# Third propagation of a two-layer graph network: 16 tiles gathered ahead of three late chunks' messages

## The chip, the cores and the metric

The kernel runs on one core of a Trainium2 chip. The metric is the device time of one launch in microseconds (us), as the median of several runs. TensorE (PE) multiplies matrices, VectorE (DVE), ScalarE (ACT) and GpSimd (POOL) work on elements, SyncE (SP) only issues DMAs. Engines run by themselves and meet at semaphores. An edge's row is fetched by an indirect DMA that GpSimd issues; every other DMA comes from SyncE.

## The reference

Two residual layers on 3125 nodes of 256 features with 50,000 edges that are sorted by destination. The first layer propagates twice with edge weights; the second runs a small network on each edge's source row, chosen by the edge's relation (0 or 1), sums by destination and puts the sum through gates and three dense layers.

```python
h = jnp.maximum(_layernorm(x, axis=-1), 0.0)
x = x + _L0_gnn_ref(h, edge_weight, L0_gnn_W1, L0_gnn_W2, src, dst)   # twice: segment_sum((h @ W)[src] * weight, dst)
h = jnp.maximum(_layernorm(x, axis=-1), 0.0)
S = h[src]
msgs = jnp.where((rel == r)[:, None], edge_nn(S, W_rel[r], b_rel[r]), msgs)   # r = 0, 1; edge_nn: relu twice
agg = jax.ops.segment_sum(msgs, dst, num_segments=n_nodes)
gates = agg @ W_ih.T + b_ih + b_hh            # then sigmoid(o) * tanh(sigmoid(i) * tanh(g)), three dense layers
x = x + (relu(relu(hn @ W1.T + b1) @ W2.T + b2) @ W3.T + b3)
```

## The kernel before

Nodes are cut into 25 chunks of 128, edges into 392 tiles of 128, four tiles making a quad. The kernel makes three propagations, each over all edges: the first on the table of normed rows (`table_hidden`), the second on `table_mid`, the third on `table_messages`, where the edge network's result stands for every node and both relations (it is computed by node, since it depends on source and relation alone).

**Two ways for an edge.** The first part of the tiles is gathered: GpSimd issues one indirect DMA a tile (`gather_quad`, L651) into one of four slots of `rows`, which hold a quad each. TensorE multiplies the quad by a selection matrix (`multiply_quad`, L1444, into `quad_ps`), ScalarE copies it (L1193), TensorE spreads it over a window of nodes (`sum_unit`, L1457) and VectorE adds it to `acc` (L895), once for a unit of two quads. GpSimd may fill a slot again once the quad that lay in it is multiplied, so it runs at most four quads ahead. 59 quads are gathered in each of the first two propagations, 83 in the third. The last tiles are built instead: for each, VectorE makes two operands (L1015 or L1020, and L1023), TensorE multiplies them (`build_tile`, L1671), and VectorE adds the result to a block of weights `parts[0]` or `parts[1]` (L1034). When a group of 24 or 30 tiles stands in a block, TensorE multiplies all chunks' rows, held in `front` or `back`, by it (`group_steps`, L1705: 50 products into `dense_ps`), and VectorE adds them (`group_add`, L1052). In the third propagation two groups are built for either relation, since `front` holds the messages of one relation at a time; `load_messages` (L543) brings them.

**Order.** All engines walk through the same slots, one a quad, and tables of numbers say what lies in which slot: `BUILDS` (propagation, first slot, slots, group, relation, place), `PRODUCTS`, `CLEARS` (ScalarE zeroes a block in five pieces, L1181) and `STARTS` (the slot from which a chunk or, in the third propagation, a pair of chunks goes through its dense stages, one stage a slot and five in all). Thirteen of the third propagation's first 30 built tiles lie before its slot 0. `ORDER[1]`, the order of the chunks in the second propagation, ends with the chunks 15, 12, 13 and 14; `last_chunks` does the end of 13 and all of 14 after the last slot. The last chunk's buffers (`rel_sum[1]` and others) lie in `rows`.

**Between propagations** GpSimd waits for the whole table:

```python
                if p == 2:
                    pool.wait_ge(messages_stored, 16 * CHUNKS)
```

**At the start** VectorE takes statistics of x in five groups of chunks, ScalarE norms them (L1175), and of each group VectorE norms `SHARES[g]` chunks itself (L702, L705). VectorE then runs the checks on the edges' order (L724 to L793): the flags are summed (L1432) and read by every engine in `path`; zero lets it take the fast path, all that is described here. GpSimd issues its first gather when it has read the flag and the five stores of `table_hidden` have landed. SyncE issues the loads of the weights (L500) when they have landed too.

## Time and profile before

| | us |
|---|---|
| median of three runs | 1116.14 (1114.08 to 1118.44) |
| the profiled execution's own time | 1118.58 |
| its span | 1116.8 |
| PE busy | 930.7 (83%) |
| POOL busy | 782.6 (70%) |
| DVE busy | 510.1 (46%) |
| ACT busy | 266.6 (24%) |

The slots of a propagation are counted from 0. GpSimd's busy time is its issuing of gathers, 804 in all. The first propagation's gathers begin at 30.14 us, the second's at 342.04, the third's at 664.60. A group of rows gives the engine, the line, the operation, the tiles (out<-in) and, in brackets, how long the engine was idle before it and which event ended that. A matmul of 32-bit floats stands as two instructions (so x8 is a quad of four).

### The profile page before, as it was taken

The page shows a single profiled execution, that of the slowest core. Times are in us where ns is not written, and L with a number is a line of the kernel's source. Part 1 is how long each engine was busy: PE and PEld are TensorE (multiplying, and loading weights), DVE is VectorE, ACT ScalarE, POOL GpSimd, SP SyncE. Part 2 cuts the span into 40 slices and gives each one's busy share as a digit, 9 for nine tenths or more (in the row PEclk, how much of TensorE's full clock was granted, in tenths as well). Part 3 has the DMA queues.
Part 4 walks back from the last instruction along what each step waited for, and adds up shares of the span by engine and source line. Part 5 has one row for each costly group of instructions (what it writes and reads, how often), then busy time and mean ns, then how long its engine had stood idle before and what let it go on. Part 6 is the DMA issues. An engine that isn't in the chain of part 4 may idle for free.

```text
span 1116.8 us, 16051 instructions
## 1 busy us (share of the span) xinstructions
PE 930.7 (83%) x5434; PEld 687.8 (62%) x5434; DVE 510.1 (46%) x1632; ACT 266.6 (24%) x601; POOL 782.6 (70%) x822
## 2 busy tenths in 40 slices
PE   0769899899997999999998887897897499967666
PEld 0447677677675677888887553575565267645444
DVE  7847567677611222232332348653455355212221
ACT  6212131221011122333334630022113011111223
POOL 3777777777765777777776717777777777777770
PEclk9989999999998999999999989999999689998999
DMA  8563746644336745767444435333333733333340
GB/s 273 173 207 111 218 126 196 213 118 114 114 105 214 204 117 156 220 204 211 146 121 116 128 101 179 104 103 115 112 110 105 227 100 114 114 114 102 115 121 31
DMA packets 96734, 161.13 MB, mean 144 GB/s; under 512 B 15431, under 2 KB 70406, under 8 KB 96519
## 3 DMA queue, kind: packets, MB, share of 16 engines
q0 software_dynamic: 38592, 105.43, 32.4%
q1 hardware_dynamic: 58055, 54.60, 15.8%
q8 instruction: 47, 0.77, 0.3%
q14 instruction: 40, 0.33, 0.1%
HBM read 132.84 MB, written 27.14 MB: 143 GB/s over the span
## 4 chain that ended last, share of the span: by engine, by line
PE 76%; DVE 10%; issue 10%; ACT 2%; DVEq 1%; DMA 0%; ACTq 0%
PE dense_ps L1705 29%; PE build_ps L1671 13%; PE quad_ps L1444 9%; PE window_ps L1457 4%; PE ps_a L1507 2%; DVE part L1034 2%; PE ps_c L1541 2%; PE ps_b L1557 2%; PE ps_a L1557 2%; PE ps_c L1557 2%; PE ps_a L1541 2%; PE ps_c L1530 2%; PE ps_a L1567 2%; PE ps_b L1530 2%; DVE keyed L1023 1%
## 5 line engine op out<-in xcount | busy, mean ns | idle before, releaser
L651 POOL DMA_INDIRECT rows<-table_messages,msg_idx x332 | 321.6, 969 | 124.8 <-issue 99.3
L651 POOL DMA_INDIRECT rows<-table_hidden,src_idx x236 | 227.5, 964 | 86.0 <-issue 85.1
L651 POOL DMA_INDIRECT rows<-table_mid,src_idx x236 | 224.2, 950 | 89.2 <-issue 68.2
L1705 PE MATMUL dense_ps<-part,front 128*128 128x256 f32 (+1 forms) x1000 | 228.0, 375 | 7.5 <-issue 7.5
L1034 DVE TENSOR_TENSOR part<-build_ps,part 128x300 f32 x276 | 128.6, 466 | 193.1 <-PE build_ps L1671 170.5
L1671 PE MATMUL build_ps<-keyed,lo_hot 128*128 128x300 f32 x552 | 196.5, 463 | 18.6 <-DVE part L1034 10.7
L1705 PEld LDWEIGHTS dense_ps<-part,front 128*128 128x128 f32 x1000 | 187.3, 194 | 37.8 <-issue 19.0
L1444 PE MATMUL quad_ps<-rows,sel 128*32 128x256 f32 x1608 | 136.7, 408 | 85.5 <-issue 64.0
L895 DVE TENSOR_TENSOR acc<-window_ps,acc 128x192 f32 x102 | 35.9, 352 | 327.9 <-PE window_ps L1457 327.5
L1671 PEld LDWEIGHTS build_ps<-keyed,lo_hot 128*128 128x128 f32 x552 | 100.4, 202 | 79.7 <-issue 39.3
L1193 ACT ACTIVATE spread_rows<-quad_ps 128x256 f32<-128x256 f32 x102 | 39.1, 383 | 396.9 <-PE quad_ps L1444 376.0
L1705 PE MATMUL dense_ps<-part,back 128*128 128x216 f32 (+1 forms) x600 | 126.0, 359 | 3.3 <-DVE acc L1052 3.3
L1705 PEld LDWEIGHTS dense_ps<-part,back 128*128 128x128 f32 x600 | 111.8, 192 | 16.1 <-issue 5.0
L1444 PEld LDWEIGHTS quad_ps<-rows,sel 128*32 128x32 f32 x1608 | 34.6, 109 | 139.1 <-issue 108.3
L1457 PEld LDWEIGHTS window_ps<-spread,spread_rows 128*128 128x128 f32 (+1 forms) x408 | 62.0, 195 | 15.0 <-ACT spread_rows L1193 6.3
L1181 ACT ACTIVATE part<-zeros 128x1280 f32<-128x1280 f32 x50 | 62.1, 1268 | 26.7 <-PE dense_ps L1705 26.7
L1457 PE MATMUL window_ps<-spread,spread_rows 128*128 128x96 f32 (+1 forms) x408 | 61.2, 273 | 2.6 <-ACT spread_rows L1193 2.5
L1023 DVE TENSOR_SCALAR keyed<-row_f,key 128x300 f32<-128x300 f32 x156 | 60.8, 390 | 0.0
L1015 DVE TENSOR_SCALAR lo_hot<-row_f,lo_f,weight 128x128 f32<-128x128 f32 x156 | 55.7, 357 | 0.0
L1023 DVE TENSOR_SCALAR keyed<-row_f,key_rel 128x300 f32<-128x300 f32 x120 | 47.4, 395 | 0.0
L874 DVE TENSOR_TENSOR sel<-row_f,dst_off 128x256 f32<-128x256 f32 x102 | 42.3, 415 | 3.2 <-issue 3.0
L1274 ACT ACTIVATE out_rows<-rel_sum 128x256 f32<-128x256 f32 (+1 forms) x48 | 19.8, 417 | 82.2 <-DVE rel_sum L926 80.0
(213 smaller groups left out, 889.0 us busy)
## 6 DMA issues: line engine op xcount, KB each, us to landing
kept_parts<-part SPq DMA_DIRECT2D x4, 2700.0 KB, 12.5
part<-kept_parts SPq DMA_DIRECT2D x20, 540.0 KB, 6.7
front<-table_messages SPq DMA_DIRECT2D x2, 3072.0 KB
table_messages<-out_rows SPq DMA_DIRECT2D x23, 256.0 KB
rows<-table_messages,msg_idx POOLq DMA_INDIRECT x332
rows<-table_hidden,src_idx POOLq DMA_INDIRECT x236
rows<-table_mid,src_idx POOLq DMA_INDIRECT x236
front<-x SPq DMA_DIRECT2D x5, 640.0 KB, 7.6
```

What stands on the lines that cost most here:

```text
L651: pool.indirect_dma_start(rows[:, slot, s, :], None, table[p][:, :], bass.IndirectOffsetOnAxis(ap=index, axis=0))\
L1015: nc.vector.tensor_scalar(lo_hot[:, j % AHEAD, :], row_f[:, 0:P], lo_f[:, t:t + 1], weight[:, t + FIRST_BUILT:t + FIRST_BUILT + 1], ALU.is ...
L1023: nc.vector.tensor_scalar(keyed[:, j % AHEAD, :, :].rearrange("p c n -> p (c n)"), row_f[:, :], own_key, None, ALU.is_equal).then_inc(oper ...
L1034: nc.vector.tensor_tensor(window, build_ps[j % 2][:, 0:CHUNKS * NARROW] .rearrange("p (c n) -> p c n", n=NARROW), window, ALU.add)\
L1181: nc.scalar.activation(parts[place][:, piece * PIECE:(piece + 1) * PIECE, :], zeros[:].rearrange("p k n -> p (k n)").unsqueeze(1) .to_broa ...
L1444: last = nc.tensor.matmul(quad_ps[place * SPAN:(place + 1) * SPAN, 0:D], sel[:, unit % 2 * BLOCK + t % BLOCK, :], rows[:, own % SLOTS, s, ...
L1457: last = nc.tensor.matmul(window_ps[:, k * WIDE:(k + 1) * WIDE], spread_rows[0:n, own % 2, k * P:(k + 1) * P], spread[0:n, own % 2, :], st ...
L1530: last = nc.tensor.matmul(ps[:, j * P:j * P + m], w_rel[:, r, k, j * P:(j + 1) * P], hidden_t[v][:, k, 0:m], start=(k == 0), stop=(k == K ...
L1541: last = nc.tensor.matmul(cols, rel1_t[v][:, r, k, 0:m], w_rel[:, r, k, :], start=(k == 0), stop=(k == K - 1))
L1557: last = nc.tensor.matmul(ps[:, j * 2 * P:j * 2 * P + m].rearrange("p (c n) -> p c n", n=P), w_ih[:, k, col:col + P], pair_sums(c, k), sta ...
L1671: nc.tensor.matmul(build_ps[j % 2][:, 0:CHUNKS * NARROW], lo_hot[:, j % AHEAD, :], keyed[:, j % AHEAD, :, :], start=True, stop=True).then_ ...
L1705: last = nc.tensor.matmul(dense_ps[:, k * WINDOW:k * WINDOW + w], table_rows[:, c, k * P:(k + 1) * P], parts[own.place][:, c, 0:w], start= ...
```

## The change

**Late chunks.** The chunks 12, 13 and 14 are called late. `table_messages` is cut in an early part (22 chunks) and a late part (3). Third-propagation gathers of the first four quads (16 tiles) read the early part, and GpSimd waits for 22 chunks' stores ahead of them; ahead of quad 4 it waits for the late stores. The indices of the 16 tiles' edges whose source is late are set to 0 and their weight in `known` is zeroed; these edges are built instead. A new build of 16 narrow tiles (72 columns, slots 0 to 4) goes to `late_part`, a corner of `parts[0]`, and in slot 5 `late_product` multiplies it by the late messages (12 matmuls of 160 columns) and `late_add` adds it to `acc`. ScalarE writes late messages into `front` (relation 0) and `late_rows` (relation 1) and not into `out_rows`. The last chunk's buffers now lie in `keyed` and `lo_hot`, so `rows` is free for gathers. The load of relation 0's messages is issued ahead of the last three chunks' stores.

**Third propagation's tables.** Builds and products of the two groups and relations move; no tile is built before slot 0; each product takes 13 slots and not 14 or 15; two clears move from the second propagation's last slots to slots 10 to 13, and others to 25 to 27 and 38 to 40. Pairs start one slot earlier (slots 9, 17, ... , 65, 69, 73, 77, 81), the last one after the last slot as before. VectorE makes the selection matrix of a propagation's first unit ahead of its wait for cleared sums.

**Checks.** ScalarE copies the tiles' first destinations to SBUF, GpSimd makes the offsets and the checks (34 instructions after `steps`), TensorE sums eight terms, VectorE takes their largest value (`excess_sum`) and casts it. `spread_keys` lies ahead of the flag, `split_sources` ahead of the branch. `SHARES` is (0, 0, 0, 0, 2). The load of `seq_i` moves ahead of three loads of x. `message_arrays` grows from 4 instructions to 11, and `late_keys` adds 15 small ones.

```diff
-SHARES = (1, 1, 1, 2, 2)
+SHARES = (0, 0, 0, 0, 2)
...
+LATE_FIRST, LATE_CHUNKS, EARLY_QUADS = 12, 3, 4
+LATE_END = LATE_FIRST + LATE_CHUNKS
+LATE_TILES = EARLY_QUADS * QUAD
+LATE_WINDOW = 160
+LATE_GROUP, LATE_PLACE = GROUPS_BUILT, PARTS
...
-          Building(2, -4, 9, 4, 0, 1), Building(2, 5, 12, 5, 0, 0), Building(2, 23, 15, 4, 1, 1),
-          Building(2, 38, 14, 5, 1, 0))
+          Building(2, 0, 5, LATE_GROUP, None, LATE_PLACE),
+          Building(2, 5, 10, 4, 0, 1), Building(2, 15, 12, 5, 0, 0), Building(2, 29, 13, 4, 1, 1),
+          Building(2, 42, 13, 5, 1, 0))
...
-CLEARS = (None, (0, 3, 3), (0, 12, 4), (0, 21, 4), (0, 30, 4), (0, 39, 4), (1, 43, 5), (1, 51, 5), (2, 21, 2),
-          (2, 36, 2))
+CLEARS = (None, (0, 3, 3), (0, 12, 4), (0, 21, 4), (0, 30, 4), (0, 39, 4), (1, 50, 2), (1, 43, 5), (2, 10, 4),
+          (2, 25, 3), (2, 38, 3))
...
-            Product(2, 6, 15, 1, 6), Product(2, 21, 15, 0, 7), Product(2, 41, 14, 1, 8), Product(2, 55, 14, 0, 9))
+            Product(2, 15, 13, 1, 7), Product(2, 28, 13, 0, 8), Product(2, 43, 13, 1, 9), Product(2, 56, 13, 0, 10))
...
-STARTS = ({4 * c + 6: c for c in range(14)}, {4 * c + 6: c for c in range(14)}, {4 * c + 10: c for c in range(0, 18, 2)})
+STARTS = ({4 * c + 6: c for c in range(14)}, {4 * c + 6: c for c in range(14)}, {4 * c + 9: c for c in range(0, 18, 2)})
...
-STARTS[2].update({70: 22, 78: 18, 82: 19, 88: 20})
+STARTS[2].update({69: 22, 77: 18, 81: 19, 88: 20})
...
+        early_messages = table[2][0:REL * EARLY_NODES, :]
+        late_messages = table[2][REL * EARLY_NODES:REL * N_NODES, :]
...
-            rel_sum = [sb("rel_sum", [P, REL, D]), spare(10, REL)]
-            hidden = [sb("hidden", [P, D]), rows[:, 3, 0, :]]
-            hidden_t = [sb("hidden_t", [P, K, P]), spare(13).rearrange("p a (k n) -> p (a k) n", k=K)]
-            rel1_t = [sb("rel1_t", [P, REL, K, P]), spare(14, REL).rearrange("p r (k n) -> p r k n", k=K)]
+            rel_sum = [sb("rel_sum", [P, REL, D])]
+            hidden = [sb("hidden", [P, D])]
+            hidden_t = [sb("hidden_t", [P, K, P])]
+            rel1_t = [sb("rel1_t", [P, REL, K, P])]
...
+        rel_sum.append(lo_hot[:].rearrange("p a n -> p (a n)").rearrange("p (r f) -> p r f", r=REL))
+        rel1_t.append(free[:, 0:REL * D].rearrange("p (r k n) -> p r k n", r=REL, k=K))
+        hidden.append(free[:, REL * D:3 * D])
+        hidden_t.append(free[:, 3 * D:4 * D].rearrange("p (k n) -> p k n", k=K))
...
+                if is_late(c):
+                    a = (c - LATE_FIRST) * P
+                    for r in range(REL):
+                        sp.dma_start(late_messages[r * LATE_CHUNKS * P + a:r * LATE_CHUNKS * P + a + P, :]
+                                     .rearrange("p (k n) -> p k n", k=K), late_messages_of(c, r)).then_inc(late_stored, 16)
+                else:
+                    a = (c if c < LATE_FIRST else c - LATE_CHUNKS) * P
+                    sp.dma_start(early_messages.rearrange("(r n) f -> n r f", r=REL)[a:a + rows_of(c), :, :],
+                                 out_rows[lane(n)][0:rows_of(c), :, :]).then_inc(messages_stored, 16)
...
-                a, last = r * N_NODES, CHUNKS - 1
-                sp.dma_start(front[:, 0:last, :], table[2][a:a + last * P, :].rearrange("(c p) f -> p c f", p=P))\
+                a, b, last = r * EARLY_NODES, r * EARLY_NODES + LATE_FIRST * P, CHUNKS - 1
+                sp.dma_start(front[:, 0:LATE_FIRST, :], early_messages[a:b, :].rearrange("(c p) f -> p c f", p=P))\
...
+                c = b + (last - LATE_END) * P
+                sp.dma_start(front[:, LATE_END:last, :], early_messages[b:c, :].rearrange("(c p) f -> p c f", p=P))\
                     .then_inc(messages_loaded[r], 16)
+                sp.dma_start(front[0:LAST_ROWS, last, :], early_messages[c:c + LAST_ROWS, :])\
+                    .then_inc(messages_loaded[r], 16)
+                if r == 1:
+                    sp.dma_start(front[:, LATE_FIRST:LATE_END, :], late_messages[LATE_CHUNKS * P:REL * LATE_CHUNKS * P, :]
+                                 .rearrange("(c p) f -> p c f", p=P)).then_inc(messages_loaded[r], 16)
...
+            pool.wait_ge(starts_copied, 1)
+            nc.gpsimd.tensor_copy(unit_gap[:, :], place_starts[:, :, 0]).then_inc(check_step, 1)
...
                 if p == 2:
-                    pool.wait_ge(messages_stored, 16 * CHUNKS)
+                    pool.wait_ge(messages_stored, 16 * (CHUNKS - LATE_CHUNKS))
+
+            def late_complete():
+                pool.wait_ge(late_stored, 16 * REL * LATE_CHUNKS)
...
+                source = early_messages if p == 2 and q < EARLY_QUADS else table[p]
                 for s, (t, _, _, _) in enumerate(tiles_of(p, q)):
                     index = (msg_idx if p == 2 else src_idx)[:, t:t + 1]
-                    pool.indirect_dma_start(rows[:, slot, s, :], None, table[p][:, :],
+                    pool.indirect_dma_start(rows[:, slot, s, :], None, source[:, :],
                                             bass.IndirectOffsetOnAxis(ap=index, axis=0))\
...
+            spread_keys()
+            dve.wait_ge(disorder_summed, 1)
+            nc.vector.tensor_reduce(excess_sum[:, :], ps_b[0][:, 0:TILES], AX_X, ALU.max).then_inc(flags_ready, 1)
+            dve.wait_ge(flags_ready, 1)
+            nc.vector.tensor_copy(disorder[:, :], excess_sum[:, :]).then_inc(path_ready, 1)
...
+            def late_add():
+
+                _, first = nc.values_load_multi_w_load_instructions(
+                    dst_i[0:1, 0:1], engines=[dve.engine], min_val=0,
+                    max_val=N_NODES - 1, skip_runtime_bounds_check_because="destinations are nodes")
+                dve.wait_ge(late_applied, 1)
+                dve.wait_ge(added, FIRST_UNIT[2] + (LATE_SLOT + 1) // 2)
+                window = acc[:, :, bass.ds(first[0], LATE_WINDOW)]
+                nc.vector.tensor_tensor(window, dense_ps[:, :].rearrange("p (k n) -> p k n", k=K)[:, :, 0:LATE_WINDOW],
+                                        window, ALU.add).then_inc(late_added, 1)
+                dve.wait_ge(late_added, 1)
...
             with dve.If(disordered == 0):
                 for p in range(PROPS):
                     if p == 0:
-                        spread_keys()
                         build_block(0, 0)
-                        split_sources()
                         for j in range(AHEAD):
...
                             build_steps(p, q)
+                        build_block(p, 0)
                         dve.wait_ge(acc_cleared, CHUNKS * p)
-                        build_block(p, 0)
...
+                        if BUILDS[u].group == LATE_GROUP:
+                            act.wait_ge(piece_applied, PIECES * FIRST_THIRD)
+                            nc.scalar.activation(late_piece(piece), zeros[:].rearrange("p k n -> p (k n)")[:, 0:LATE_WINDOW]
+                                                 .unsqueeze(1).to_broadcast([P, late_piece(piece).shape[1], LATE_WINDOW]),
+                                                 ACT.Copy).then_inc(group_cleared, 1)
+                            continue
+                        if u == LATE_BUILD + 2:
+                            act.wait_ge(late_applied, 1)
+                            act.wait_ge(late_stored, 16 * REL * LATE_CHUNKS)
...
+                if is_late(c):
+                    if order is ORDER[1]:
+                        act.wait_ge(piece_applied, PIECES * FIRST_THIRD)
+                elif stored_before(order, n) > 0:
+                    act.wait_ge(messages_stored, stored_before(order, n) * 16)
...
+            pe.wait_ge(excess_step, EXCESSES)
...
+            terms.append(excess_late[:].rearrange("p a n -> p (a n)"))
+            for n, term in enumerate(terms):
+                last = nc.tensor.matmul(ps_b[0][:, 0:term.shape[1]], ones[:, :], term, start=(n == 0),
+                                        stop=(n == len(terms) - 1))
+            last.then_inc(disorder_summed, 1)
...
+                if p == 2 and c == 0:
+                    pe.wait_ge(late_added, 1)
...
-                    gate_product(a, c, 1, ORDER[2][a - 1])
-                    mlp_third(a - 1, ORDER[2][a - 1])
-                    gate_product(a, c, 2, ORDER[2][a - 1])
+                    gate_product(a, c, 2)
...
+
...
+                pe.wait_ge(rel2_ready, REL * CHUNKS)
+                pe.wait_ge(group_added, FIRST_THIRD)
+                for k in range(K):
+                    for i in range(REL * LATE_CHUNKS):
+                        r, c = divmod(i, LATE_CHUNKS)
+                        last = nc.tensor.matmul(dense_ps[:, k * WINDOW:k * WINDOW + LATE_WINDOW],
+                                                late_messages_of(LATE_FIRST + c, r)[:, k, :], late_part[:, i, :],
+                                                start=(i == 0), stop=(i == REL * LATE_CHUNKS - 1))
+                last.then_inc(late_applied, 1)
...
-                                pe.wait_ge(messages_loaded[BUILDS[own.build].relation], 32)
+                                r = BUILDS[own.build].relation
+                                pe.wait_ge(messages_loaded[r], 16 * (3 + r))
+                                pe.wait_ge(late_added, 1)
...
+                        if p == 2 and q == LATE_SLOT:
+                            late_product()
```

Three places in the engines' orders. SyncE at the end of the second propagation; `out_rows` and `rows` are the messages of chunks on their way to the table, `front` in the load is where relation 0's messages go. Before:

```order
L536 DMA table_messages<-out_rows 128x2x256 x13
L536 DMA table_messages<-rows 128x2x256
L543 DMA front<-table_messages 128x24x256
L545 DMA front<-table_messages 53x256
L552 DMA out<-out_rows 128x2x256 x4
```

And now:

```order
L609 DMA table_messages<-out_rows 128x2x256 x11
L616 DMA front<-table_messages 128x12x256
L619 DMA front<-table_messages 128x9x256
L621 DMA front<-table_messages 53x256
L605 DMA table_messages<-front 128x256
L605 DMA table_messages<-part 256x1x128
L605 DMA table_messages<-front 128x256
L605 DMA table_messages<-part 256x1x128
L605 DMA table_messages<-front 128x256
L605 DMA table_messages<-part 256x1x128
L631 DMA out<-out_rows 128x2x256 x4
```

The load moved ahead of the stores of the three late chunks, each of which became two.

TensorE from the end of the second propagation; `dense_ps<-w_rel_sb` is the last chunk's last product, `quad_ps<-rows,sel` a quad. Before:

```order
L1541 MATMUL quad_ps<-w_rel_sb,rows 128x256 x2
L1541 MATMUL dense_ps<-w_rel_sb,rows 128x256 x2
L1671 MATMUL build_ps<-keyed,lo_hot 128x300 x13
L1444 MATMUL quad_ps<-rows,sel 32x256 x4
L1671 MATMUL build_ps<-keyed,lo_hot 128x300 x3
L1444 MATMUL quad_ps<-rows,sel 32x256 x4
```

And now:

```order
L1724 MATMUL quad_ps<-w_rel_sb,keyed 128x256 x2
L1724 MATMUL dense_ps<-w_rel_sb,keyed 128x256 x2
L1627 MATMUL quad_ps<-rows,sel 32x256 x4
L1856 MATMUL build_ps<-keyed,lo_hot 128x72 x3
L1627 MATMUL quad_ps<-rows,sel 32x256 x4
L1856 MATMUL build_ps<-keyed,lo_hot 128x72 x3
L1640 MATMUL window_ps<-spread,spread_rows 128x96 x2
```

Thirteen wide builds stood ahead of the first quad; now the quad comes first, and three narrow builds a slot follow.

TensorE from the third propagation's last quad; `ps_a`, `ps_b` and `ps_c` from `acc` are the gates of the last pair but one, `quad_ps<-acc` the last pair's first gate. Before:

```order
L1444 MATMUL quad_ps<-rows,sel 32x256 x4
L1567 MATMUL ps_a<-gate_o,w_sb 128x256 x2
L1457 MATMUL window_ps<-spread,spread_rows 128x96 x2
L1574 MATMUL ps_a<-mlp_t,w_sb 128x256
L1557 MATMUL ps_a<-acc,w_ih_sb 128x128 x4
L1557 MATMUL ps_b<-acc,w_ih_sb 128x128 x4
L1581 MATMUL dense_ps<-w_sb,mlp_t 128x256
L1581 MATMUL build_ps<-w_sb,mlp_t 53x256
L1557 MATMUL ps_c<-acc,w_ih_sb 128x128 x4
L1557 MATMUL quad_ps<-acc,w_ih_sb 128x256 x4
```

And now:

```order
L1627 MATMUL quad_ps<-rows,sel 32x256 x4
L1764 MATMUL dense_ps<-w_sb,mlp_t 128x256
L1764 MATMUL build_ps<-w_sb,mlp_t 53x256
L1640 MATMUL window_ps<-spread,spread_rows 128x96 x2
L1740 MATMUL ps_b<-acc,w_ih_sb 128x128 x4
L1740 MATMUL ps_c<-acc,w_ih_sb 128x128 x4
L1740 MATMUL quad_ps<-acc,w_ih_sb 128x256 x4
```

Two dense layers of the third last pair and the first gate of the one behind it moved ahead of the last quad.

## Rows read from the trace of the kernel before

**Rows 1.** Page, costliest groups: the third propagation's gathers on GpSimd.

```profile
L651 POOL DMA_INDIRECT rows<-table_messages,msg_idx x332 | 321.6, 969 | 124.8 <-issue 99.3
```

**Rows 2.** Timeline, GpSimd (start us, us, instruction [idle before, releaser]): gathers, from all passes.

```profile
30.14 1.14 POOL L651 DMA_INDIRECT rows<-table_hidden,src_idx  x1 [14.43 <-issue]
...
641.70 0.95 POOL L651 DMA_INDIRECT rows<-table_mid,src_idx  x1 [0.30 <-issue]
664.60 0.95 POOL L651 DMA_INDIRECT rows<-table_messages,msg_idx  x1 [21.96 <-DMA table_messages<-rows]
...
1088.14 0.95 POOL L651 DMA_INDIRECT rows<-table_messages,msg_idx  x1 [0.30 <-issue]
```

**Rows 3.** Waits from 664 us to the end: total us, times, longest.

```profile
PE quad_ps L1444 <- issue: 47.1, 36, 5.3
...
PE quad_ps L1444 <- DVE sel L880: 18.9, 7, 3.4
...
POOL rows L651 <- PE quad_ps L1444: 3.6, 5, 1.4
```

**Rows 4.** Timeline, the start, several engines.

```profile
8.28 1.64 PE L1429 MATMUL ps_a<-dst_f,ones 1*128 1x392 f32 x2 [8.28 <-DVE dst_f L710]
...
14.88 0.84 POOL L632 TENSOR_TENSOR steps<-seq_f 128x391 f32<-128x391 f32 x1
...
21.55 1.58 ACT L1175 ACTIVATE back<-front,shift,rstd 128x256 f32<-128x256 f32 x3 [0.23 <-DVE shift L692]
...
22.85 0.56 DVE L724 TENSOR_TENSOR dst_off<-dst_f,ps_a 128x392 f32<-128x392 f32 x1
...
26.66 0.82 SPq L500 DMA_DIRECT2D w_prop_sb<-w_prop  x2
...
28.32 0.16 DVE L795 CAST disorder<-ps_b 128x1 int32<-128x1 f32 x1 [0.68 <-PE ps_b L1432]
```

**Rows 5.** Timeline, start of the second propagation: first selection matrix, TensorE's first quad.

```profile
341.74 0.42 DVE L874 TENSOR_TENSOR sel<-row_f,dst_off 128x256 f32<-128x256 f32 x1
...
351.81 1.08 PE L1444 MATMUL quad_ps<-rows,sel 128*32 128x256 f32 x8 [5.34 <-issue]
```

**Rows 6.** Timeline, from the second to the third propagation: stores, VectorE's last sum, first quad.

```profile
642.75 0.36 SPq L536 DMA_DIRECT2D table_messages<-out_rows  x1
...
661.33 0.42 DVE L926 TENSOR_TENSOR rows<-dense_ps,b_rel_all 128x256 f32<-128x256 f32 x1 [0.44 <-PE dense_ps L1541]
...
662.22 0.36 SPq L536 DMA_DIRECT2D table_messages<-rows  x1
...
678.24 1.08 PE L1444 MATMUL quad_ps<-rows,sel 128*32 128x256 f32 x8 [2.30 <-DVE sel L880]
```

**Rows 7.** Groups from 664 us on: TensorE's builds and products (busy, mean ns of one).

```profile
L1705 PE MATMUL dense_ps<-part,front 128*128 128x256 f32 x400 | 100.8, 393 | 7.5 <-issue 7.5
L1671 PE MATMUL build_ps<-keyed,lo_hot 128*128 128x300 f32 x238 | 88.9, 475 | 6.4 <-DVE part L1034 5.8
```

**Rows 8.** Timeline, the load of relation 1's messages and TensorE's two waits behind it.

```profile
876.97 5.86 SPq L545 DMA_DIRECT2D front<-table_messages  x1
...
884.59 1.08 PE L1444 MATMUL quad_ps<-rows,sel 128*32 128x256 f32 x8 [5.31 <-issue]
...
894.49 2.90 PE L1705 MATMUL dense_ps<-part,front 128*128 128x256 f32 x6 [7.52 <-issue]
```

**Rows 9.** Busy time by stretch: us, PE, PEld, DVE, ACT, POOL (instructions), PEclk, DMA share, GB/s.

```profile
740.00:876.00 136.00, 110.53 (x621) 79.20 (x624) 67.97 (x206) 30.05 (x55) 103.40 (x108) 0.97 0.38 109
876.00:950.00 74.00, 60.09 (x315) 42.14 (x316) 34.23 (x105) 7.63 (x19) 54.60 (x58) 0.86 0.51 152
```

**Rows 10.** Chain of waits that ended last, its end: start us, us, what.

```profile
1091.05 1.92 PE quad_ps L1444 x8
1092.97 1.83 PE ps_a L1567 x4
...
1100.89 1.73 PE quad_ps L1557 x8
```

345 lines of the change are left out of this document (219 added, 126 removed).

## The prediction

> **What bounds the kernel now.** The table of busy shares says TensorE 83%, GpSimd 70%, and would have one look at TensorE alone. The costliest groups say otherwise for the third propagation: GpSimd is busy 0.969 us a gather and idle some 0.30 us behind each, with nothing that releases it [rows 1]. From the first to the last of its 332 gathers 423.54 us pass [rows 2], 1.280 us a tile or 5.12 a quad, which is the engine's own pace: it waited for TensorE only five times, 3.6 us in all, while TensorE waited 66.0 us for quads or their selection matrix [rows 3]. So GpSimd sets the third propagation, and its end follows from the start of its gathers. The last quad's gather is issued by 1089.09, the quad is multiplied from 1091.05 [rows 2, 10], and 25.8 us of dense stages follow. The second propagation waits for TensorE more than for gathers, but hangs on the first's end; the first begins with a gather at 30.14. Three places can thus give time: the first gather, the 22.0 us in which GpSimd waits for the last message [rows 2], and what follows the last quad. One thing can take it: TensorE, whose waits are the room in which the change puts its new work.
>
> **1. Start.** Before, the flag is cast at 28.32 to 28.48 and the first gather issued at 30.14, 1.66 us later; the table's last store had landed by 26.66, when SyncE went on [rows 2, 4]. With the flag early, the store decides. ScalarE norms 23 chunks and not 18, at 0.53 us each (1.58 for three), but it idled between groups; I count its last to end near 22.8 (before 23.13), so the stores end at 26.66 or up to 0.4 earlier. Does the flag come in time? GpSimd's 34 new instructions: three of 391 columns, bounded by 0.51 (a cast, in the same place as the row of 0.84) and 0.84 [rows 4]; four of 60 to 156 at half of that; 27 short ones at 0.1 to 0.2. That is 5 to 10 us, taken as 7. They begin when the destinations are copied (product ends at 9.92, copy about 0.5) and `steps` is done, near 11, so they end at 18 (16 to 21). TensorE sums 1,211 columns, 3.1 times the 392 that took 1.64 [rows 4], so 5.1, then reduce and cast 0.8: flag at 23.9, gathers free at 25.6 (23 to 29). The store is the later of the two: first gather at 26.7, **3.5 us earlier** (1.2 to 3.9). TensorE and VectorE keep up, since keys and split sources now lie ahead of the flag. Everything in the first two propagations then moves with it; I know of no fixed time there.
>
> A rule speaks against this part. The same subtraction of destinations takes VectorE 0.56 us, and GpSimd's row of like width 0.84, 1.5 times [rows 4]. The Trainium skill, "GPSIMD Engine Reference", section 4.1 Engine selection, puts elementwise work on VectorE, as GpSimd is about 2 times slower with two inputs. By that factor `dst_off` would be 1.1 us; as an estimate from that page the seven wide ones grow by about 1.5 us together, the flag frees the gathers at 27.1, and this term is 3.0 and not 3.5.
>
> **2. Second propagation's arrays.** VectorE gets 7 more instructions of 392 columns at 0.56 [rows 4] and 15 short ones, some 6 us with their waits, ahead of the first selection matrix at 341.74. TensorE's first quad comes at 351.81, so 10.1 less the matrix's 0.9 covers it [rows 5]: nothing, and each us beyond 9 would cost one.
>
> **3. The 16 tiles.** Early messages: the 22nd chunk's store is issued at 642.75; the last store, issued at 662.22, released GpSimd at 664.60, 2.38 later [rows 2, 6]. So early gathers can start at 645.1, and GpSimd is free (its last of the second propagation ends at 642.65, rows 2). The slots they need were multiplied by 645. Sixteen at 1.26 us end near 665.3. Quad 4 needs the late stores: the second of two is issued 0.36 behind 662.22, so lands at 665.0; and quad 0 multiplied: TensorE is done with the last chunk when VectorE reads it at 661.33, the selection matrix takes about 1 us more, so quad 0 is through at 664. All three meet near 665.5. Before, quad 4 was due at 664.60 + 4 x 5.12 = 685.1: **19.6 us**; I take 19.4. At the least 15 (late stores at 669.5), at the most 20.1.
>
> **4. TensorE's room.** Its third-propagation waits for quads are 66.0 us, 0.8 a slot [rows 3]. The last 14 slots, where they come too late to be used, hold 11 of them at that mean; I take 16, since nothing but gathers holds TensorE there, so 50 can be used before. The gathers' lead of 19.4 eats as much. Thirteen builds move from ahead of slot 0 into slots: at two instructions of 475 ns each 12.4 us, but they took the place of waiting from 663.18 to 678.24 [rows 6, 7], so they are no new work and only lose that cover, which the 19.4 already counts. New are 16 narrow builds, between 0.2 and 0.95 each (72 of 300 columns; the whole row): 3 to 15 us, taken as 10 since VectorE's hand-over stays; 12 late products of 160 columns at two instructions of at most 393 ns [rows 7], 5 to 9 us, taken as 6; and a wait of half a us for VectorE's add at each of 12 pairs, which now start in the slot of their last unit. That is 22; 50 - 19.4 - 22 leaves 9. GpSimd stays the bound in the mean. Products in slots 28 to 40 are denser (3.85 and not 3.33 matmuls a slot, 0.4 us), against 0.8 us of waits a slot.
>
> The load of relation 1's messages is the tight place. Issued at 876.97, it held the product up to 894.49, and a gathered quad by 5.31 us on the way [rows 8]. TensorE fell 15 us behind the gathers, and the five waits of GpSimd come from there. Before, the product was due 1 slot and a half behind the load; now two slots and a half (load behind slot 40, product in slot 43), 5 us more. So TensorE falls less far back, and GpSimd's waits, 3.6 less 5 x 0.30 of normal gap, go: **2.1 us** (-6 to 2.1).
>
> **5. Tail.** Behind the last quad, ahead of the last pair's first gate, there are now two half products, the window, and two gates: in the chain from 1092.97 to 1100.89 [rows 10] the 1.83 product, the second layer with ScalarE's answer and a gate fall away. I count 1.0 + 0.6 + 0.9, then a wait until VectorE has written the result (1.5 behind the window) and 1.1: 1097.1. **3.8 us** (2.5 to 4.5).
>
> **Sum.** 3.5 + 19.4 + 2.1 + 3.8 = 28.8. Against the profiled execution's own 1118.58 this gives 1089.8; it lies 2.4 above the median of 1116.14, so by that the forecast is 1087.3.
>
> **Rivals.** (a) TensorE becomes the bound in slots 28 to 55, the room of 9 us being spent: 16 narrow builds at 0.95 and a gathered quad held up again would cost 5 to 10 us of gathers, 1092 to 1098. For it: 110.53 busy of 136 before the load [rows 9]; against: 0.8 us of waits a slot there. (b) Late stores queue behind the early load. The load took up to 17.5 us [rows 8]; issued at 645.1 it would end at 662.6, just when the last store is issued. A few us late, quad 4 waits: 1088 to 1092. The Trainium skill, "DMA: Bandwidth & Descriptors", section Queues, rings and completion order, says that an engine takes SyncE's descriptors in ring order, which is this rival's reason; no row shows it yet. (c) The flag comes at 29 or later: 1090. (d) The early gathers give nothing, because something holds quad 4 until its old time: 1106.7, still over 0.5% faster. (e) Slower than before: TensorE at its lower clock, from slot 28 to the end. Between 876 and 950 the granted clock was 0.86 of the full 2.4 GHz [rows 9]; the last quad took 1.92 us, others 1.08 [rows 6, 10]. The room of 9 and the gain of 28.8, with the half percent 34.4, have to be used up first: it decides once some 43 us of work at full clock more than before run at half of it, and each us beyond adds one to 1121.7. Against: TensorE waits less, and before it was slow behind waits [rows 8].
>
> **Chances.** Forecast (1084 to 1091) 0.56; (a) 0.20; (b) 0.10; (c) 0.07; (d) 0.04; (e) 0.02; a better case, TensorE's waits and tail at their best, 0.01. The likeliest is 1087.3. The range of eight in ten, 1083.5 to 1096, takes in (b), (c) and most of (a). A measurement tells 0.5%, 5.6 us, from no change: faster 0.96, same 0.02, slower 0.02.
>
> **What would show it.** First gather near 26.7; third propagation's first at 645 and its 17th at 665.5, with the last near 1062; quads 10 to 27 again waiting for gathers; GpSimd with no wait for TensorE beyond 1 us behind slot 43; 22 us from the last quad to the end. A 17th gather past 668 speaks for (b), GpSimd's waits of over 5 us on TensorE for (a), a last quad early but a long tail against step 5. The forecast is wrong altogether if TensorE's quads lag 15 us or more behind the gathers from slot 10 on.

## The result: 17.7 us faster where 28.8 were forecast

| | before | after |
|---|---|---|
| median of four runs, us | 1116.53 (1114.08 to 1118.44) | 1098.85 (1097.59 to 1100.35) |
| the profiled execution's own time | 1118.58 | 1100.35 |
| its span | 1116.8 | 1098.5 |

The ratio of after to before is 0.9841, with a 95% interval of 0.9819 to 0.9863. The sign was right; 1098.85 lies outside the range of 1083.5 to 1096. The two profiled spans differ by 18.3 us. Five marks that each have a row (the first gather of each propagation, the first gather of the third propagation's quad 4, the last gather, the end) say where they come from:

| stretch | before | after | gained | forecast |
|---|---|---|---|---|
| start to the first gather | 30.14 | 35.41 | -5.3 | 3.5 |
| to the second propagation's first gather | 311.9 | 313.4 | -1.5 | 0 |
| to the third propagation's quad 4 | 343.0 | 320.6 | 22.4 | 19.4 |
| to the last gather | 403.1 | 401.3 | 1.8 | 2.1 |
| to the end | 28.7 | 27.8 | 0.9 | 3.8 |

In a second profiled execution of the same kernel (after_again, 1104.97) the five stretches gained -4.4, -0.4, 16.9, 1.3 and 0.8. So the 22.4 of the third stretch is luck of one execution, and its 3.0 above the forecast hides a part of the miss.

The largest miss is the start, 8.8 of the 10.5 us. Its rows are below: timeline of the changed kernel, start (start us, us, engine, line, operation, [idle before, releaser]).

```profile
1.67 6.37 DVE L861 CAST row_f<-row_i 128x300 f32<-128x300 int32 x1 [1.67 <-POOL lane_i L693]
...
2.02 5.85 POOL L697 MEMSET acc<- 128x6912 f32 x1
...
8.13 1.72 DVE L833 BATCH_NORM_STATS2 bn<-front 128x6 f32<-128x256 f32 x5
...
10.73 1.64 PE L1608 MATMUL ps_a<-dst_f,ones 1*128 1x392 f32 x2 [10.73 <-DVE dst_f L865]
...
12.97 0.26 POOL L719 COPY unit_gap<-starts 128x49 f32<-128x49 f32 x1 [3.00 <-ACT starts L1332]
...
13.67 1.01 POOL L722 TENSOR_TENSOR dst_off<-dst_f,starts 128x392 f32<-128x392 f32 x1
...
16.54 3.83 POOL L760 TENSOR_SCALAR flags<-starts 128x1 f32<-128x1 f32 x13
...
20.45 1.65 POOL L775 TENSOR_SCALAR excess<-dst_off 128x391 f32<-128x391 f32 x1
...
25.40 1.56 POOL L777 TENSOR_SCALAR steps<-steps 128x391 f32<-128x391 f32 x1
26.93 0.30 POOL L777 TENSOR_SCALAR far<-far 128x24 f32<-128x24 f32 x1
27.29 1.67 PE L1614 MATMUL ps_b<-excess,ones 128*128 128x391 f32 x2 [14.92 <-POOL far L777]
...
28.83 0.82 SPq L566 DMA_DIRECT2D w_prop_sb<-w_prop  x2
...
32.23 0.61 PE L1614 MATMUL ps_b<-excess_late,ones 128*128 128x32 f32 x2
...
33.58 0.15 DVE L919 CAST disorder<-excess_sum 128x1 int32<-128x1 f32 x1
...
35.41 1.22 POOL L799 DMA_INDIRECT rows<-table_hidden,src_idx  x1 [8.18 <-issue]
```

Read it backwards. The first gather comes 1.68 us behind the flag (before, 1.66), which is cast by 33.73; the table had landed by 28.83, when SyncE went on. So the flag decides, as before [rows 2, 4] and against the forecast. TensorE sums the eight terms from 27.29 to 32.84, behind GpSimd's last term. GpSimd works at its checks without a gap from 12.97 to 27.23, 14.3 us. And they begin late, since VectorE's first instruction, a cast of 300 columns, took 6.37 us while GpSimd cleared `acc`; the statistics began at 8.13, before at 5.67. The same cast took 0.3 at its place of before.

The other end of the change did its work. Timeline, from the second to the third propagation: GpSimd's last gather of the one and first of the other, the first and the last late store on SyncE's queue, and the first gather of quad 4.

```profile
646.49 0.95 POOL L799 DMA_INDIRECT rows<-table_mid,src_idx  x1 [0.30 <-issue]
...
649.10 0.94 POOL L799 DMA_INDIRECT rows<-table_messages,msg_idx  x1 [1.67 <-DMA table_messages<-out_rows]
...
652.66 3.40 SPq L605 DMA_DIRECT2D table_messages<-front  x1
...
665.72 0.53 SPq L605 DMA_DIRECT2D table_messages<-part  x1
...
669.41 0.94 POOL L799 DMA_INDIRECT rows<-table_messages,msg_idx  x1 [0.38 <-DMA table_messages<-part]
```

The wait of 21.96 us at 664.60 [rows 2] is down to 1.67, and 16 gathers stand where it was. Behind them quad 4 waited 0.38 us.

Waits of the changed kernel from 649 us to the end (total us, times, longest):

```profile
POOL rows L799 <- issue: 98.4, 323, 0.3
...
PE quad_ps L1627 <- issue: 27.0, 15, 5.1
...
POOL rows L799 <- PE quad_ps L1627: 2.1, 7, 0.3
```

GpSimd's seven waits for TensorE are all as short as its usual gap, where five had taken up to 1.4 [rows 3]. It sets the pace still, with less room behind it: TensorE waited for gathered quads 27.0 us, before 47.1. In the stretch behind the load of relation 1's messages TensorE was held up less: the product waited 2.04 us and a quad at most 1.41, where it had been 7.52 and 5.31 [rows 8]. The granted clock was 0.98 (before 0.86, rows 9); busy time by stretch, columns as in rows 9:

```profile
864.00:944.00 80.00, 68.91 (x376) 48.97 (x376) 43.23 (x132) 11.47 (x27) 60.88 (x63) 0.98 0.49 146
```

The tail, timeline of the changed kernel: the last quad but one, the last gather, the gate that now stands ahead of the last quad, the last quad.

```profile
1068.57 1.08 PE L1627 MATMUL quad_ps<-rows,sel 128*32 128x256 f32 x8 [5.07 <-issue]
...
1070.71 0.95 POOL L799 DMA_INDIRECT rows<-table_messages,msg_idx  x1 [0.30 <-issue]
...
1074.16 2.04 PE L1740 MATMUL ps_a<-acc,w_ih_sb 128*128 128x128 f32 x8 [0.72 <-ACT mlp_t L1489]
1076.14 1.64 PE L1627 MATMUL quad_ps<-rows,sel 128*32 128x256 f32 x8
```

Before, TensorE waited 3.56 us ahead of the last quad and multiplied it 1.96 us after its last gather was issued [rows 2, 10]. Now it waits 5.07 us one quad earlier, is then busy with the work that was moved ahead, and comes to the last quad 4.48 us after the gather. The tail is shorter behind the quad and longer in front of it.

### The profile page after: what moved, and what is told of

Read it like the earlier page. It is cut to its first block, busy times and chain, and to the rows that moved or that the text cites. A ratio compares the mean times of both kernels' runs of the same rounds, so it can differ in the third digit from the quotient of the medians.

```text
span 1098.5 us, 16334 instructions
## 1 busy us (share of the span) xinstructions
PE 943.4 (86%) x5504; PEld 704.5 (64%) x5504; DVE 523.9 (48%) x1657; ACT 272.5 (25%) x612; POOL 795.4 (72%) x856
## 4 chain that ended last, share of the span: by engine, by line
PE 78%; DVE 10%; issue 8%; ACT 2%; DVEq 2%; POOL 1%; ACTq 0%; POOLq 0%
PE dense_ps L1906 29%; PE build_ps L1856 14%; PE quad_ps L1627 8%; PE window_ps L1640 4%; PE ps_a L1740 2%; PE ps_a L1690 2%; DVE part L1184 2%; PE ps_a L1724 2%; PE ps_c L1724 2%; PE ps_b L1740 2%; PE ps_c L1713 2%; PE ps_c L1740 2%; PE ps_b L1713 2%; PE ps_a L1750 1%; DVE keyed L1171 1%
## 5 line engine op out<-in xcount | busy, mean ns | idle before, releaser
L1906 PE MATMUL dense_ps<-part,front 128*128 128x256 f32 (+1 forms) x1000 | 225.6, 373 | 2.9 <-issue 2.0
L1184 DVE TENSOR_TENSOR part<-build_ps,part 128x300 f32 (+1 forms) x292 | 132.2, 453 | 188.2 <-PE build_ps L1856 166.4
L1856 PE MATMUL build_ps<-keyed,lo_hot 128*128 128x300 f32 (+1 forms) x584 | 199.1, 449 | 18.4 <-DVE part L1184 11.6
L1627 PE MATMUL quad_ps<-rows,sel 128*32 128x256 f32 x1608 | 134.3, 402 | 48.1 <-issue 42.8
L1856 PEld LDWEIGHTS build_ps<-keyed,lo_hot 128*128 128x128 f32 x584 | 106.1, 202 | 76.4 <-issue 39.7
L1906 PE MATMUL dense_ps<-part,back 128*128 128x216 f32 (+1 forms) x600 | 130.9, 370 | 3.0 <-DVE acc L1204 3.0
L1906 PEld LDWEIGHTS dense_ps<-part,back 128*128 128x128 f32 x600 | 116.3, 199 | 16.7 <-issue 5.2
L1454 ACT ACTIVATE out_rows<-rel_sum 128x256 f32<-128x256 f32 (+1 forms) x44 | 18.3, 417 | 78.6 <-DVE rel_sum L1067 76.1
```

Source lines behind the costliest of these rows:

```text
L1184: nc.vector.tensor_tensor(window, build_ps[j % 2][:, 0:chunks * NARROW] .rearrange("p (c n) -> p c n", n=NARROW), window, ALU.add)\
L1627: last = nc.tensor.matmul(quad_ps[place * SPAN:(place + 1) * SPAN, 0:D], sel[:, unit % 2 * BLOCK + t % BLOCK, :], rows[:, own % SLOTS, s, ...
L1856: nc.tensor.matmul(build_ps[j % 2][:, 0:chunks * NARROW], lo_hot[:, j % AHEAD, :], keyed[:, j % AHEAD, 0:chunks, :], start=True, stop=True ...
L1906: last = nc.tensor.matmul(dense_ps[:, k * WINDOW:k * WINDOW + w], table_rows[:, c, k * P:(k + 1) * P], parts[own.place][:, c, 0:w], start= ...
```

## The experiments

All are edits of the changed kernel. A ratio is to the kernel before, run on the same chip.

### The start

**The cast behind the norms (row_late).**

```diff
             dve.wait_ge(iota_made, 3)
-            nc.vector.tensor_copy(row_f[:, :], row_i[:, :]).then_inc(iota_ready, 1)
...
+            nc.vector.tensor_copy(row_f[:, :], row_i[:, :]).then_inc(iota_ready, 1)
             spread_keys()
```

> One edit to the changed kernel: the cast of row_f (300 columns), which took VectorE 6.37 us at 1.67 while GpSimd cleared acc, stands behind the norms again, as before the change. Theory 1, the first gather waits for the flag, and the flag's chain begins late because the cast holds up VectorE: statistics begin at 5.7 and not 8.13, dst_f is cast 2.4 us earlier, with it GpSimd's checks and the flag, so the first gather comes at 33.0 and not 35.41 and the kernel gains 2.4 us (about 1096.5). Theory 2, GpSimd's own work sets the start of its checks (it cleared acc until 7.87 and made steps until 9.97): the checks start at 10.5 at best and the gain is the same 2.4. Rival, the cast's length has nothing to do with its place (it waits for an input): then it is long again at its new place and holds up the split sources, and nothing is gained. The cast's duration tells: 0.30 us by theories 1 and 2.

Timeline of this kernel, start:

```profile
21.20 0.30 DVE L914 CAST row_f<-row_i 128x300 f32<-128x300 int32 x1
...
27.02 0.82 SPq L566 DMA_DIRECT2D w_prop_sb<-w_prop  x2
...
32.53 1.22 POOL L799 DMA_INDIRECT rows<-table_hidden,src_idx  x1 [7.17 <-issue]
```

The cast took 0.30, the stores landed 1.8 us earlier and the first gather came 2.9 earlier. The median, 1098.42, does not show it: the ratio is 0.9849 (0.982 to 0.9879), the changed kernel's 0.9841. By the changed kernel's first profile this kernel is 4.7 us ahead at the second propagation's first gather, 1.8 at the third's and 1.0 behind at quad 4, whose wait (3.12 us here) ended with the late stores. By its second profile (after_again) it is ahead at all five marks, by 2.0, 2.7, 2.7, 2.5 and 3.5. The cast is thus a cause of 2 to 3 us of the start, shown at the marks and not in the median. The stores now end 0.36 us later than before [rows 4]. That is not the price of ScalarE's five more chunks: in acc_after below, where no cast is held up, they end at 26.37, 0.3 earlier than before.

**The 13 comparisons on VectorE, the sum term by term (limits_dve).**

```diff
-                nc.gpsimd.tensor_scalar(flags[:, n:n + 1], starts[:, tile:tile + 1], float(limit), None, op)\
-                    .then_inc(excess_step, 1)
...
             spread_keys()
+                nc.vector.tensor_scalar(flags[:, n:n + 1], starts[:, tile:tile + 1], float(limit), None, op)\
+                    .then_inc(limit_step, 1)
...
-            pe.wait_ge(excess_step, EXCESSES)
...
+                if ready is None:
+                    pe.wait_ge(limit_step, LIMITS)
+                else:
+                    pe.wait_ge(excess_step, ready)
```

> Two edits to the changed kernel: the 13 comparisons of one column that fill flags are made by VectorE behind the spread keys (before the change they took it 0.93 us; GpSimd takes 3.83), and TensorE sums the eight terms one by one, each when it is ready, in place of all behind the last. Theory, GpSimd's checks and the sum behind them set the flag: GpSimd ends at 23.4 and not 27.23, the wide terms are summed beside it, the last term ends near 26, the flag is cast at 27 and not 33.58. Then the table's stores decide (SyncE went on behind them at 28.83), first gather at 28.9 and not 35.41, 6.5 us gained: about 1092.3 if the later propagations keep pace. Rival, the start is hidden, since TensorE and not the gathers holds the first two propagations: first gather earlier, but the second propagation's first gather (348.79) moves by less than 2 us and the time stays near 1098.

Timeline of this kernel, start:

```profile
24.84 0.88 DVE L915 TENSOR_SCALAR flags<-starts 128x1 f32<-128x1 f32 x13
...
27.02 0.15 DVE L920 CAST disorder<-excess_sum 128x1 int32<-128x1 f32 x1
...
28.87 0.82 SPq L567 DMA_DIRECT2D w_prop_sb<-w_prop  x2
...
29.68 1.23 POOL L788 DMA_INDIRECT rows<-table_hidden,src_idx  x1 [6.50 <-DMA table_hidden<-back]
```

The 13 comparisons take VectorE 0.88 us and took GpSimd 3.83. The flag comes at 27.17 and the releaser of the first gather has changed from the flag's "issue" to the table's store. It comes 5.7 us earlier than in the changed kernel. At the second propagation it is 8.1 ahead, since the first propagation took 311.0 us and in the changed kernel's first profile 313.4; by the second profile (312.3) the two figures are 4.8 and 6.1. Median 1094.73, ratio 0.9815 (0.9785 to 0.9844), an interval that overlaps the changed kernel's. The rival of a hidden start falls: what the start gives arrives at the second propagation's first gather.

**Both (start_both).** The two edits together.

> Both edits together: the cast of row_f behind the norms, the 13 comparisons on VectorE and the sum term by term. Theory: stores end 2.4 us earlier (SyncE goes on at 26.4), the flag is cast near 25, so the stores decide still: first gather at 26.5, 8.9 us before the changed kernel's 35.41, as the prediction had it (26.7), and the time about 1090. If TensorE takes over in the first propagation, a part of it is lost: the gain is read at the second propagation's first gather, 340 if all of it comes through, 345 if half.

The flag is cast by 25.56, the stores have landed by 27.02 and the first gather comes at 27.83, 7.6 us earlier. The second propagation begins at 339.20, 9.6 earlier, the third at 642.32. Median 1092.45, ratio 0.9798 (0.9768 to 0.9828), 4.8 us less than the changed kernel's by the ratios, with intervals that still touch. The prediction had the first gather at 26.7 with the store as the later of the two: with the flag out of the way that part holds but for 1.1 us. Of these, 0.8 is the time from SyncE's going on to the gather, which the prediction left out; limits_dve and no_checks show the same 0.8.

**Without the checks' second half (no_checks).**

```diff
-            for n, (tile, limit, op) in enumerate(limits):
-                nc.gpsimd.tensor_scalar(flags[:, n:n + 1], starts[:, tile:tile + 1], float(limit), None, op)\
...
-                nc.gpsimd.tensor_scalar(over, of, float(-bound), 0.0, ALU.add, ALU.max).then_inc(excess_step, 1)
...
-            pe.wait_ge(excess_step, EXCESSES)
+            pe.wait_ge(check_step, 12)
+            last = nc.tensor.matmul(ps_b[0][:, 0:256], ones[:, :], zeros[:].rearrange("p k n -> p (k n)"), start=True, stop=True)
```

> The changed kernel without the checks' second half: the 13 comparisons and the nine excess terms on GpSimd are left out, and TensorE sums zeros in their place (256 columns, two instructions), so the order of the edges is taken as given. Everything else, the offsets among it, is as in the changed kernel. Theory, the flag alone holds the first gather: it comes when the stores have landed, at 28.9, 6.5 us earlier, the same as with the comparisons moved; no gain over that kernel shows that the stores decide from there on. Rival, the gathers are held by the queue of weight loads or by something else behind the stores: first gather later than 30.

First gather at 27.98, released by the table's store, 0.8 us behind the 27.18 at which SyncE went on. That is where start_both has it with all checks made, so there the checks cost nothing. The median of 1096.47 (1093.72 to 1099.13, ratio 0.9839, 0.9805 to 0.9873) does not tell it from the changed kernel, though the profiled execution, 1095.45, began its second propagation 7.5 us earlier.

**The clearing of `acc` behind `steps` (acc_after), one execution.**

```diff
-            nc.gpsimd.memset(acc[:], 0.0).then_inc(const_made, 1)
             pool.wait_ge(zero_made, 1)
...
+            nc.gpsimd.memset(acc[:], 0.0).then_inc(const_made, 1)
             grouped, gapped = 7, 12
```

> The changed kernel with one instruction of GpSimd in another place: the memset of acc (6912 columns, 5.85 us) stands behind steps and not ahead of the identity matrix. The cast of row_f stays VectorE's first instruction. Theory, VectorE's cast took 6.37 us because it ran beside this memset (2.02 to 7.87, the cast 1.67 to 8.04): it takes 0.3 to 0.6 here, and statistics begin when x has landed, at 5.7 to 6.5. What then runs beside the memset (batch statistics) is not slowed in proportion, since two earlier kernels had theirs beside GpSimd's comparisons at 0.35 a chunk. Rival, the cast waits for an input of its own: 6 us again. The checks begin some 2 us later, so the time says little.

Timeline of this kernel, start:

```profile
1.67 0.57 DVE L861 CAST row_f<-row_i 128x300 f32<-128x300 int32 x1 [1.67 <-POOL lane_i L693]
...
5.58 1.73 DVE L833 BATCH_NORM_STATS2 bn<-front 128x6 f32<-128x256 f32 x5 [3.26 <-DMA front<-x]
...
9.96 5.86 POOL L716 MEMSET acc<- 128x6912 f32 x1
...
10.44 1.73 DVE L833 BATCH_NORM_STATS2 bn<-front 128x6 f32<-128x256 f32 x5
...
26.37 0.82 SPq L566 DMA_DIRECT2D w_prop_sb<-w_prop  x2
...
37.07 1.22 POOL L799 DMA_INDIRECT rows<-table_hidden,src_idx  x1 [7.18 <-issue]
```

The cast at the same place takes 0.57, so it was the memset beside it that stretched it to 6.37; an input of its own is ruled out. The statistics beside the memset (10.44) take 1.73, as anywhere. ScalarE's last norm ends at 22.50 (before 23.13) and SyncE goes on at 26.37 (before 26.66), so the prediction's 22.8 and 26.3 to 26.66 hold where VectorE is not held up. The checks began later, and with them the first gather came (37.07): the flag again. The collision has a finer grain than one cast: in row_late a cast of 24 columns stood first and lasted 6.24 us in the records, yet the statistics began at 5.44 beside it and took 2.47, 0.7 more than alone, and in no_checks the 300 columns were cast in 0.56 and the 24 behind them in 5.91. The Trainium skill, "SBUF — State Buffer", section "SBUF: two separate sides", says that VectorE in a two-port mode and GpSimd take one pair of ports by an exclusive lock, and whoever comes second waits for the whole instruction. The trace agrees for the cast (6.37 beside the memset, 0.57 without it); that statistics do not use such a mode is consistent with their 1.73. The order does not come out of the records: the cast's begins at 1.67 and the memset's at 2.02, yet the cast was held up and the memset (5.85) was not.

### The 16 tiles

**Waiting for the late stores ahead of quad 0 (no_early).**

```diff
-                        if p == 2 and q == EARLY_QUADS:
+                        if p == 2 and q == 0:
                             late_complete()
```

> The changed kernel, with GpSimd waiting for the late chunks' stores ahead of the third propagation's first quad and not ahead of its fifth; all else (the build and product of the 16 tiles' late edges, tables, stores) stays. Theory, the 16 gathers are what gained in the third propagation and they count in full, since GpSimd sets its pace: first gather at 669.4, the fifth quad's at 689.5 in place of 669.41, all later gathers 20 us later, time 1118 to 1119, that is no better than before the change. Rival, TensorE was the bound for part of the way in the changed kernel: the loss is 15 us or less, and TensorE's lag behind the gathers (5 to 10 us in slots 8 to 55) shrinks to 4.

Timeline of this kernel, GpSimd:

```profile
669.36 1.02 POOL L799 DMA_INDIRECT rows<-table_messages,msg_idx  x1 [23.04 <-DMA table_messages<-part]
...
689.43 0.95 POOL L799 DMA_INDIRECT rows<-table_messages,msg_idx  x1 [0.30 <-issue]
```

Median 1118.06, ratio 1.0017 (1.0 to 1.0034): the whole gain of the change is gone and nothing is left beside it. Quad 4 begins 344.3 us behind the second propagation's first gather; in the eleven other profiled executions with the early gathers 322 to 326, in the changed kernel's first profile 320.6. The 16 gathers give 18 to 24 us there and 19.6 by the ratios, and count in full, as the theory had it.

**The load behind the late stores (load_back).**

```diff
-                    if n == CHUNKS - LATE_CHUNKS:
-                        sp.wait_ge(messages_stored, 16 * (CHUNKS - LATE_CHUNKS))
-                        load_messages(0)
...
                 sp.wait_ge(late_stored, 16 * REL * LATE_CHUNKS)
+                sp.wait_ge(messages_stored, 16 * (CHUNKS - LATE_CHUNKS))
+                load_messages(0)
```

> The changed kernel with relation 0's messages loaded behind the late chunks' stores and not ahead of them. In the changed kernel the fifth quad's first gather waited 0.38 us for the late stores, in two other runs of kernels like it 1.7 and 2.7. Theory, the late stores do not suffer from the load (it was issued 15 us before them) and the 0.4 to 2.7 are the stores' own landing: the last late store lands as before, fifth quad at 669.4 to 670, time within 1 us of the changed kernel. Rival, the load still holds the queue when the late stores are issued: SyncE issues them 1 to 3 us earlier here, the fifth quad starts by 668.5, and the time falls by about 1 us. It would cost only if the product in slot 15 came to wait for the load: not expected, it is 60 us behind.

Timeline of this kernel, the last late store and quad 4:

```profile
664.37 0.53 SPq L605 DMA_DIRECT2D table_messages<-part  x1
...
668.16 0.95 POOL L798 DMA_INDIRECT rows<-table_messages,msg_idx  x1 [0.47 <-DMA table_messages<-part]
```

From the issue of the last late store to quad 4 it is 3.79 us, in the changed kernel 3.69. The load does not delay that store. It did hold up SyncE at the first late store, whose issue took 3.40 us in the changed kernel and 0.33 here, long before the last was due. Median 1098.73, ratio 0.9848 (0.9819 to 0.9877), no difference. In all profiles with early gathers but product3's, quad 4 waited for the late stores, 0.4 to 3.1 us, and began 3.2 to 3.8 us behind the issue of the last one, where the last store of before took 2.38 [rows 2, 6]. The longer waits come from a last late store that is issued later: 16.6 us behind the propagation's first gather in the changed kernel's first profile, 19.1 in its second.

### TensorE's room

**The late product three times (product3).**

```diff
-                for k in range(K):
+                for k in 3 * tuple(range(K)):
```

> The changed kernel with the late chunks' product made three times over (36 matmuls of 160 columns in place of 12; the last result stands). This adds 24 matmuls, 48 instructions, at 0.2 to 0.4 us each: 10 to 15 us of TensorE in slot 5, where it lies 8 to 10 us behind the gathers already. Theory, the room in TensorE's waits is small there: GpSimd may run four quads (20 us) ahead, TensorE's lag grows to 20 to 24 us, GpSimd waits for a few us at slots 8 to 12, and the time rises by 0 to 5 us. If the third propagation has no room left (TensorE is its bound on the whole), all 10 to 15 us show: 1109 or more. If it has the 9 us or more of the prediction, nothing shows beyond 2 us.

TensorE fell 6.5 to 7.8 us behind the changed kernel in slots 6 to 12, and the distance was gone by slot 72. The gathers, 0.8 us earlier than the changed kernel's at the propagation's start, were 1.6 later at slot 66 and 0.7 at the end. Waits of this kernel from 648 us on:

```profile
POOL rows L799 <- issue: 98.6, 323, 0.5
...
PE quad_ps L1627 <- issue: 19.0, 7, 4.5
...
POOL rows L799 <- PE quad_ps L1627: 3.8, 8, 1.3
```

The 24 added products took 7.8 us of TensorE, and its waits for quads fell from 27.0 to 19.0: the added work went into them. GpSimd's waits for TensorE grew from 2.1 to 3.8 us, and 1.5 us of the added work show at the last gather. Median 1099.63, ratio 0.9877 (0.9834 to 0.9919), no difference that the intervals show. So some 6 us of room were there; this run does not reach the prediction's 9. GpSimd is the bound.

### The tail

**The starts of before (tail_old) and one start moved back (tail_b).**

```diff
-STARTS[2].update({69: 22, 77: 18, 81: 19, 88: 20})
+STARTS[2].update({70: 22, 78: 18, 82: 19, 88: 20})
```

with `4 * c + 10` for the other pairs and the end of before in tail_old; in tail_b only

```diff
+STARTS[2].update({69: 22, 77: 18, 82: 19, 88: 20})
...
+                    gate_product(a, c, 1, ORDER[2][a - 1])
-                    gate_product(a, c, 2)
+                    gate_product(a, c, 2, ORDER[2][a - 1])
```

> The changed kernel with the pairs' starts of before: all one slot later (10, 18, ..., 70, 74, 78, 82), and the end behind the last slot in the order of before. Seen so far: from the last quad but one to the end it is 29.93 us in the changed kernel and 31.12 before; TensorE waits 5.07 us ahead of that quad and runs at 0.50 to 0.64 of its clock behind it, with the pair's gate ahead of the last quad. Theory, the tail's gain was 1.2 us at this point and the rest was given back by the wait that moved one slot ahead: the last quad but one to the end becomes 31, the time 1 us more than the changed kernel's (about 1100). Rival, the prediction's own term holds and something else ate it: 3.8 us more, about 1102.5. Second rival, nothing at all is gained by the earlier starts: 1098.8.

> The changed kernel with one start moved back, the last pair but one from slot 81 to 82: its first gate (2.04 us at low clock) stands behind the last quad and no longer ahead of it. Theory, TensorE's waits in slots 80 to 82 share out differently, a part of the 5.07 us stands ahead of the last quad, and since all TensorE's work from the last quad but one on comes in a row, the gate's place is worth less than 1 us: 1098 to 1100, and the last quad follows its last gather by 2 us in place of 4.48. Rival, the last quad is what the end hangs on, and the 2.5 us by which it is multiplied earlier are gained: about 1096.4.

| last gather to the end, us | |
|---|---|
| before | 28.66 |
| tail_old | 28.19 |
| changed kernel, two executions, start_both and no_early | 27.8 each |
| row_late, limits_dve, no_checks, load_back, product3, acc_after | 24.9 to 25.6 |
| tail_b | 24.15 |

The kernel of three edits below has tail_b's tail and took 26.07. All in the third and fourth line of the table have the same tail in the code. They differ in the granted clock behind TensorE's wait. Busy time by stretch, 12 us from the last quad but one, the changed kernel's and then row_late's:

```profile
1068.50:1080.50 12.00, 11.21 (x50) 7.31 (x50) 1.14 (x4) 2.21 (x6) 2.55 (x3) 0.63 0.15 44
```

```profile
1069.00:1081.00 12.00, 11.09 (x61) 7.76 (x62) 1.79 (x5) 3.31 (x10) 2.58 (x3) 0.82 0.18 55
```

The granted clock is the last number but two. At 0.63 of 2.4 GHz TensorE gets through 50 instructions in 12 us, at 0.82 through 61. In the first case the two quads ahead had waited too (1.19 and 5.07 us), in the second one only (4.95). All ten executions fall apart this way. In the four of the third line the granted clock over the 12 us was 0.60 to 0.64, and the quad ahead of the last but one had waited 1.2 to 1.3 us. In the six of the fourth line it was 0.81 to 0.86, and that quad's record shows no wait. In before and tail_old it was 0.86. Which of the two is the cause of the other no run shows. The tail_old kernel took 1101.55 (ratio 0.9879, 0.9844 to 0.9914), 2.7 above the changed kernel's 1098.85, but the intervals of the ratios overlap; tail_b took 1097.02 (0.9842, 0.9806 to 0.9879). With tail_b the last quad follows its gather closely again:

```profile
1071.05 0.95 POOL L799 DMA_INDIRECT rows<-table_messages,msg_idx  x1 [0.30 <-issue]
...
1073.88 1.06 PE L1628 MATMUL quad_ps<-rows,sel 128*32 128x256 f32 x8 [0.75 <-issue]
```

So the earlier starts are worth 0.3 to 3.3 us against tail_old, by what the clock does, and 0.8 to 3.8 against before. At before's own clock they are worth 3.0 to 3.8, inside the step's range of 2.5 to 4.5; the 1.2 expected with tail_old is between. Tail_b's 1097.02 lies between its theory (1098 to 1100) and its rival (1096.4). Whether tail_b is faster than the changed kernel its intervals don't tell.

### The changed kernel again, and a better one

> The changed kernel itself once more, unedited, beside the next runs on the same chip, so that they can be compared with it and not by way of the kernel before alone. Expected: 1097 to 1100, first gather at 35. Its profile also tells whether the low clock behind TensorE's 5 us of waiting ahead of the last quad but one is there each time (then the last gather to the end takes 27.8 us) or not (25).

> The changed kernel with three edits that were run apart or in pairs: row_f's cast behind the norms, the 13 comparisons on VectorE with the sum term by term, and the last pair but one from slot 81 to 82. Theory: the start gives 6 to 7 us of its 7.6 (first gather 27.8 and not 35.4) and the tail 1.5 to 3.6 (last gather to the end 24.2): 1089 to 1091, which is the prediction's own range reached by mending its first term. Rival, the two overlap, since TensorE bounds the first two propagations: 1092.5, no better than the two edits at the start alone.

| same chip | median, us | ratio to before |
|---|---|---|
| before | 1116.58 | 1 |
| changed kernel again | 1100.29 (1099.42 to 1104.97) | 0.9854 (0.9829 to 0.9879) |
| three edits (row_late, limits_dve and tail_b in one) | 1092.88 (1091.37 to 1094.74) | 0.9786 (0.9761 to 0.9811) |

First gather of the three edits, timeline of GpSimd:

```profile
27.83 1.47 POOL L788 DMA_INDIRECT rows<-table_hidden,src_idx  x1 [6.49 <-DMA table_hidden<-back]
```

It is 7.4 us faster than the changed kernel beside it, and its intervals do not touch. Its marks lie 6.7 (first gather), 7.1 (second propagation), 7.0 (third) and 7.9 us (last gather) ahead: the start's gain goes through all three propagations. Its tail is 26.07. It takes 1092.88, inside the range of the prediction; with start_both (0.9798) it shows no difference, so the third edit is worth nothing that can be measured. With both fixes of the start the forecast's own range is reached, which bears out that its first term was the one that failed.

## Why the prediction was wrong

**Step 1, the start, failed.** It had the right rival (c, "the flag comes at 29 or later: 1090") with a chance of 0.07, and it is what happened, further out than the rival went: 33.73. Of the 9.8 us between the 23.9 of the forecast and that, 7.3 are GpSimd's 34 instructions, taken as 7 (bounds 5 to 10), measured 14.3. The 27 short ones were put at 0.1 to 0.2 each; the 13 comparisons took 0.295. The wide ones were bounded by 0.84, a subtraction; a subtraction took 1.01 and each of the two scalar operations with two steps 1.65 and 1.56. The factor of about 2 with two inputs, which the prediction takes from the Trainium skill, "GPSIMD Engine Reference", section 4.1 Engine selection, and weighed as 1.1 us for `dst_off`, was nearer than the row that it preferred: the trace has 1.01 against VectorE's 0.56. It did not reach the rest. Another 2.0 are the later begin, 12.97 and not 11: the cast of `row_f` was moved to VectorE's first place, and the prediction did not cost that move at all (in row_late the checks begin at 11.15). TensorE's sum took 5.55 (forecast 5.1), reduction and cast 0.75 (0.8), flag to gather 1.68 (1.66). The error was an upper bound taken from one row of another operation; so the step's own range for the first gather (23 to 29 by the flag) ended 6 us short.

**First propagation.** "Everything then moves with it" missed by 1.5 in the profiled execution. Over the other runs the stretch takes 310.6 to 313.3, and before 311.9: no term of its own, as forecast.

**Step 2, VectorE's arrays: right.** The first selection matrix of the second propagation was ready at 354.76, and the first quad was multiplied at 359.21, 10.4 us behind the first gather (before 9.8); nothing waited for the arrays.

**Step 3, the 16 tiles: mechanism right, 22.4 where 19.4 was taken.** That is above the step's own upper end of 20.1. The eleven other profiled executions give 17 to 21 against before's 343.0, the changed kernel's second 16.9, and no_early takes 20 away; so 19.4 was a fair size and the 22.4 a good execution. The early gathers began 2.6 us behind GpSimd's last of the second propagation (reckoned 3.4); quad 4 waited 0.38 us. Part of the 22.4 is that GpSimd waited 5 times for TensorE in the second propagation and not 11; in the second profile it waited 13 times.

**Step 4, TensorE's room and the end of its waits: right.** 1.8 where 2.1 was forecast (1.3 in the second profile), GpSimd's waits for TensorE are as short as its usual gap, and product3 puts some 6 us more into the room. The 16 narrow builds took 9.7 us (10 taken) and the late product 4.8 (6 taken). Rival (a) did not come.

**Step 5, the tail: direction right, a term missing, and the clock not foreseen.** 0.9 where 3.8 was forecast (2.5 to 4.5). From the last quad to the end it takes 22.4 us, as forecast (22). The step counted what fell away behind the last quad and not that it came to stand ahead of it: the last quad begins 5.4 us behind the begin of the last gather, before 2.9. In the six executions whose granted clock was like before's (0.81 to 0.86) it begins 3.9 to 4.5 behind, and the tail is 3.0 to 3.8 shorter than before's, inside the step's range. There the size came out although the term was missing, since 4.1 to 4.9 fell away behind the quad.

Rivals (b), (d) and (e) are answered by load_back, no_early and the granted clock, 0.94 of 2.4 GHz from the third propagation's first gather to its last, as before. What stays open: what decides which of the two clocks the tail gets, 27.8 or 25 us, what sets the spread of 5.7 us in the third stretch, and why a late store takes 0.8 to 1.5 us longer than the store of before.

## What to carry to other kernels

A check that is moved to an idle engine costs nothing only if its end, not its busy time, stays ahead of the other thing that is waited for: write both chains with their ends. Where no row shows the same operation on that engine, leave the upper end of its price open, for short instructions above all: here the dearest wide row was 0.84 us, and an operation of two steps took 1.65. Count moves of single instructions as well, the first ones of an engine too. Work that is taken from behind the last item has to go in front of it, and its price there belongs in the sum: here the last quad came 1 to 2.5 us later behind its gather.

## What the runs showed of the hardware

- A cast of 300 columns on VectorE took 6.37 us beside a memset of 5.85 us on GpSimd and 0.57 at the same place without it; batch statistics beside the same memset took 1.73, without it 1.72. Where a cast of 24 columns was held up by the memset (5.91 to 6.24), the statistics behind it took 2.1 to 2.5.
- GpSimd took 0.295 us for each comparison of one column, VectorE 0.068. Of 391 columns GpSimd took 1.56 to 1.65 for two scalar steps and 0.84 to 1.01 for a subtraction.
- Behind the wait of TensorE the granted clock was 0.63 over 12 us in one execution and 0.82 in another of nearly the same code, and the end moved by 2.7 us with it.
- Behind a load of 22 chunks on SyncE's queue the issue of the next store took 3.40 us, without the load ahead 0.33. A store issued 13 us later released its waiter as soon as without the load (3.69 and 3.79 us).
